# Windowed attention: the order of ScalarE's work within a quarter, and of VectorE's division and subtraction

**Profiler page.** How to read it: one execution, slowest core, us unless ns; L and a number is a source line. 1 busy time by engine, 2 the same in 40 slices (tenths; PEclk the granted TensorE clock), 3 DMA queues, 4 the chain that set the end, 5 groups by cost and what they waited for, 6 DMA issues and landing times. The chain is left out here.

```text
span 1927.2 us, 44659 instructions
## 1 busy us (share of the span) xinstructions
PE 1571.4 (82%) x15704; PEld 625.1 (32%) x15704; DVE 1369.3 (71%) x1941; ACT 1346.1 (70%) x2676; POOL 1274.2 (66%) x1400
## 2 busy tenths in 40 slices
PE   7799997969999789767777777777766697799999
PEld 2355553326555423212222222222211122233332
DVE  5788895168888632889999999999999615612111
ACT  7688887668888675867766776766665477555555
POOL 5666574065676431699999999999998614444443
PEclk9799999989999998867767667776676699899999
DMA  2011100001010000566655556665555000122232
GB/s 80 13 23 21 21 16 2 1 5 26 19 21 19 7 1 1 120 142 140 134 122 120 122 129 133 136 133 126 120 120 119 23 1 0 35 61 67 67 70 46
DMA packets 94061, 123.30 MB, mean 64 GB/s; under 512 B 51040, under 2 KB 70816, under 8 KB 93600
## 3 DMA queue, kind: packets, MB, share of 16 engines
q1 hardware_dynamic: 93856, 120.58, 28.0%
HBM read 97.30 MB, written 17.23 MB: 59 GB/s over the span
## 5 line engine op out<-in xcount | busy, mean ns | idle before, releaser
L1507 POOL TENSOR_TENSOR mb_hc<-mb_hst,mb_crep 128x396 f32<-128x396 f32 x512 | 515.6, 1025 | 40.2 <-DVE mb_hst L1463 35.5
L1463 DVE TENSOR_TENSOR_SCAN mb_hst<-mb_da,mb_carry,mb_dr 128x396 f32<-128x396 f32 x448 | 514.4, 1149 | 0.0
L1327 ACT ACTIVATE mb_da<-mb_rep,a_t 128x396 f32<-128x396 f32 x512 | 304.8, 619 | 154.3 <-DVE mb_hst L1463 147.0
L1449 DVE TENSOR_TENSOR mb_dr<-mb_rep,mb_brep 128x396 f32<-128x396 f32 x512 | 336.5, 657 | 5.5 <-issue 5.5
L1277 PE MATMUL mb_ysum<-mb_hc,pack_mamba 128*32 128x396 f32 x1024 | 160.4, 710 | 108.9 <-POOL mb_hc L1507 108.3
L508 POOL TENSOR_TENSOR at_km<-at_kf,pack_base 128x784 f32<-128x784 f32 x128 | 195.7, 1534 | 69.7 <-ACT at_kf L744 69.7
L1710 ACT ACTIVATE me_hid<-me_ps,pack_moe 128x396 f32<-128x396 f32 x256 | 137.0, 587 | 122.1 <-PE me_ps L1644 122.1
L1698 POOL TENSOR_TENSOR me_xm<-y,me_spread 128x396 f32<-128x396 f32 x128 | 119.8, 937 | 137.5 <-PE me_ps L1644 122.5
L1265 PE MATMUL mb_brep<-mb_bc,pack_mamba 32*128 32x396 f32 x256 | 157.5, 704 | 31.3 <-DVE mb_dr L1449 30.6
L240 POOL TENSOR_TENSOR cn_sq<-cn_xs 128x396 f32<-128x396 f32 x82 | 69.4, 849 | 162.8 <-DVE cn_xs L212 162.2
L772 ACT ACTIVATE at_pt<-at_tp 98x512 f32<-98x512 f32 x256 | 137.6, 589 | 16.5 <-PE at_tp L620 15.9
(11 more groups left out here) (216 smaller groups left out, 3206.6 us busy)
## 6 DMA issues: line engine op xcount, KB each, us to landing
mb_rep<-dt_rows SPq DMA_DIRECT2D x128, 396.0 KB, 6.8
mb_crep<-c_rows SPq DMA_DIRECT2D x128, 198.0 KB, 8.6
dt_rows<-mb_dtu SPq DMA_DIRECT2D x32, 396.0 KB, 2.4
me_spread<-pick_rows SPq DMA_DIRECT2D x30, 396.0 KB, 5.2
at_xw<-at_xw SPq DMA_DIRECT2D x60, 98.0 KB, 2.6
out_dram<-me_tok SPq DMA_DIRECT2D x32, 99.0 KB
tx_w<-txt_w_dram SPq DMA_DIRECT2D x12, 129.0 KB, 2.4
pack_swin<-swin_dram SPq DMA_DIRECT2D x2, 649.5 KB, 5.6
```

The lines of the kernel that those rows point to most:

```text
L1327: act.activation(da[:, g % DAB, :], rep[:, k % 2, w % 4, 0, :], ACT.Exp, scale=p["A"][:, w:w + 1]).then_inc(decay, 1)
L1449: dve.tensor_tensor(dr[g % DRB][:, :CH], rep[:, k % 2, w % 4, 1, :], brep[g4 % 2][:, :CH], ALU.mult).then_inc(driven, 1)
L1463: dve.tensor_tensor_scan(hst[:, g % HSB, :], da[:, g % DAB, :], dr[g % DRB][:, :CH], before, ALU.mult, ALU.add).then_inc(scanned, 1)
L1507: pool.tensor_tensor(hc[:, g % HCB, :], hst[:, g % HSB, :], crep[:, k % 2, w // 4, :], ALU.mult).then_inc(hc_done, 1)
```

**Starting point.**

| what | value |
|---|---|
| time, median of 3 runs | 1927.45 us (1926.4 to 1927.45) |
| profiled execution: its own time / its span | 1928.96 us / 1927.2 us |
| TensorE busy | 1571.4 us, 82% |
| VectorE busy | 1369.3 us, 71% |
| ScalarE busy | 1346.1 us, 70% |
| GpSimd busy | 1274.2 us, 66% |
| exponentials, L766 | 128 times, mean 860 ns |
| probability copies, L772 | 256 times, mean 589 ns |

**Computes.**

```python
qkv = (xw @ p['qkv_w'].T + p['qkv_b']).reshape(B_, N, 3, NH, HD).transpose(2, 0, 3, 1, 4)
q, k, v = (qkv[0], qkv[1], qkv[2])
attn = jnp.einsum('bhnd,bhmd->bhnm', q * SCALE, k)
attn = attn + p['rpb'][rpi].transpose(2, 0, 1)[None]
...
attn = jax.nn.softmax(attn, axis=-1)
o = jnp.einsum('bhnm,bhmd->bhnd', attn, v).transpose(0, 2, 1, 3).reshape(B_, N, C)
o = o @ p['proj_w'].T + p['proj_b']
...
# text, 12 layers
h = layernorm(x, ln_g[i], ln_b[i])
x = x + min_gru(h, W[i])
```

**Change tried.** On ScalarE a slot now runs: reciprocals (slots 1 and 3), the text's logarithm (slot 3), the exponential, the two probability copies, the projection copy (slot 0), the text step, the value copy and the text's affine step (slot 0), the key and query copies (slot 1). On VectorE the division comes behind the subtraction of its own quarter. Every operation and every wait is kept.

```diff
                     ahead = not is_last(c)
+                    if q % 2 == 1 and not is_first(c):
+                        reciprocals(c - 1, q // 2)
                     if q == 3:
                         text_from_bank(k, 4 * j + 3)
-                    if q == 0 and not within_first_two(c):
-                        proj_copy(j, c - 2)
-                    if q % 2 == 1 and not is_first(c):
-                        reciprocals(c - 1, q // 2)
+                    if not (is_first(c) and q == 0):
+                        exponential(*quarter_before(c, q))
                     if behind:
                         pt_copy(cb, qb, 0)
                         pt_copy(cb, qb, 1)
+                    if q == 0 and not within_first_two(c):
+                        proj_copy(j, c - 2)
+                    text_steps(k, 4 * j + q)
+                    if q == 0:
+                        vt_copy(j, c)
+                        text_affine(k, 4 * j)
                     if q == 1 and ahead:
                         k_copy(1 - j, c + 1)
-                    if not (is_first(c) and q == 0):
-                        exponential(*quarter_before(c, q))
-                    if q == 1 and ahead:
                         q_copies(1 - j, c + 1)
-                    if q == 0:
-                        vt_copy(j, c)
-                    text_steps(k, 4 * j + q)
-                    if q == 0:
-                        text_affine(k, 4 * j)
                     if q == 2:
                         text_from_bank(k, 4 * j + 1)
                     text_gates(k, 4 * j + q)
 
                 def finish():
-                    proj_copy(0, NCH - 2)
                     exponential(NCH - 1, 3)
                     pt_copy(NCH - 1, 2, 0)
                     pt_copy(NCH - 1, 2, 1)
+                    proj_copy(0, NCH - 2)
                     reciprocals(NCH - 1, 0)
@@
                     maximum(c, q)
+                    centre(c, q)
                     if q % 2 == 1 and not is_first(c):
                         divide(c - 1, q // 2)
-                    centre(c, q)
```

**Effect.** Run time went up by 0.57%.

| | before | after |
|---|---|---|
| time, median | 1927.45 us (1926.4 to 1931.56) | 1940.47 us (1937.79 to 1945.34) |
| ratio after / before | | 1.0057, 95% interval 1.0039 to 1.0074 |
| profiled execution: its own time / its span | | 1939.19 us / 1937.4 us |
| first key copy to last division, Swin block 1 + block 2 | 238.9 + 244.3 = 483.2 us | 244.9 + 251.4 = 496.3 us |

The account below looks back on a forecast made before the run. The prediction took no engine to bound the attention stretch alone, the loss lying in hand-overs between engines. From 1927.45 us it took 10.8 us for the root and added 6 us for the late division: about 1922.5 us, between 1907 and 1937.

Parts of the forecast that it names:

- The gain of the text's root: ScalarE, once per text layer: root ahead of the value copy brings reciprocals, division, value products 0.90 us earlier; 10.8 us gained.
- how many quarters pay for the late division: VectorE's division behind the subtraction: one quarter per two chunks pays half to all of 0.63 us; 6 us lost over 16 pairs.
- The 13.5 us of division waits: VectorE's largest wait, the division's for its reciprocal: nine waits, longest 2.9 us; the subtraction was to move into what remained.
- Exponentials before copies ... I count nothing: ScalarE: the reordering only shuffles work inside one quarter, since the next transposes need both; counted as nothing.
- The way to the other side: TensorE pays 0.63 us in nearly all 32 chunks (20 us), gains only 4 us: 1943 us; any slower result had chance 0.30.

**Why the prediction was wrong.**

It forecast 1922.5 us and a gain of 0.3%; the kernel takes 1940.47 us, 13.0 us more than before by the medians and 0.57% more by the ratio of the runs. The main cause of the loss is the division behind the subtraction: moved alone it took the kernel from 1928.17 to 1943.66 us (ratio 1.0081, 1.0061 to 1.0101). TensorE's next value products need the bank that the division frees. A pair of chunks is eight slots, counted here from 0, with a division in each odd one; the times are means over four pairs of the first block. In the kernel before, the division of slots 3 and 7 ended only 0.04 and 0.14 us behind TensorE's scores (12.38 against 12.34 us of the pair, 27.30 against 27.16), and the value products followed at once, so nearly all of a delay of the division reaches TensorE.

- **The gain of the text's root had the right size.** The prediction said that putting the root ahead of the value copy brings reciprocals, division and value products 0.90 us earlier in each of 12 layers, 10.8 us. With that step alone moved, the division of slot 5 ends 0.88 us earlier and everything from slot 6 on is as much ahead (the value products of slot 5 themselves only 0.55 us), the two blocks are 11.1 us shorter (483.2 to 472.1), and the kernel took 1913.4 us against 1928.17.
- **The step that failed: how many quarters pay for the late division.** The price of one was about right, 0.63 us forecast, 0.40 us measured in slot 3 and 0.62 us in slot 7 when the division alone was moved. But the prediction let one quarter in each pair of chunks pay half of it and the others a little, 0.4 us for a pair, 6 us in all. Measured were 1.02 us for a pair in the first block and 1.23 in the second, 15.2 us over both (483.2 to 498.4). The 13.5 us of division waits had been read as slack of the whole loop. They were not: of the nine, four of 2.85 us stood in slot 5, behind the text step, four of 0.33 us in slot 3, and one of 0.8 us in a slot 5 that no text step stands ahead of; a wait in slot 5 pays for nothing in slots 3 and 7. There the division had 0.33 us of wait, or none, for 0.96 us of subtraction. Two divisions of the kernel before, in slots 5 and 7:

```profile
208.33 0.36 DVE L928 TENSOR_TENSOR at_oc<-at_op,at_rc 128x196 f32<-128x196 f32 x1 [2.85 <-ACT at_rc L781]
...
214.39 0.35 DVE L928 TENSOR_TENSOR at_oc<-at_op,at_rc 128x196 f32<-128x196 f32 x1
```

  With the division late in slot 5 alone, on top of ScalarE's new order, nothing was lost (1919.82 us, against 1923.47 us with ScalarE's new order and the division everywhere in its old place).
- **"Exponentials before copies ... I count nothing" failed too.** The prediction looked at the exponential and the two probability copies, both needed by the next transposes, and overlooked that the same reordering moves the key copy 0.75 us later (its end in slot 1 from 6.78 to 7.54 us of the pair). GpSimd's masks start with the key copy, its text products stand behind the masks, and VectorE's scan behind those. ScalarE's new order alone took 1923.47 us, with the root alone it was 1913.4: about 10 us given back, 6.0 us of them in the attention blocks (472.1 to 478.1 us). Moving the key copy behind the exponential in the kernel with the root alone gave 1926.6 us (479.0 us in the blocks), and putting only the key copy ahead of the probability copies in ScalarE's new order gave 1910.77 us (466.7 us). In that last trace the pairs are 27.78 and 28.31 us against 28.23 and 28.51 with the root alone, so the rest of the new order does bring a little, some 0.2 to 0.45 us for a pair; the whole times differ by less than their intervals. The exponentials ahead of the copies are the likely source: the transposes of slot 3 stand behind a step of the text that follows both, and they start at 10.41 instead of 10.87 us of the pair. No run had the exponentials moved alone.
- **The way to the other side was named, with 1943 us**: the late division paid in nearly all chunks, and less than half of the root's gain coming through. The first half is what happened, 15.5 us paid. The second half came out near its number by another path, which is luck: 4.7 us were left of ScalarE's gains, but what swallowed them was the late key copy and not TensorE's own order. The case was given too small a weight; the waits by slot, which the trace of the kernel before holds, would have told it from the forecast.

The parts add up to 15.2 - 5.1 = 10.1 us in the attention blocks, the whole change costs 13.1 us there. Some 3 us come only from both together. By the traces about 2 us of them lie in the twelve inner pairs of the two blocks and the rest at the blocks' ends. In the whole change VectorE reaches slot 0 about 0.9 us earlier, and its subtraction there meets GpSimd's mask product; whether the 3 us are this was not tried. From the trace of the whole change, VectorE by line and shape:

```profile
L917 DVE TENSOR_TENSOR at_e<-at_e,at_mx 128x784 f32<-128x784 f32 x64 | 84.9, 1327 | 2.2
```

Before, the same 64 subtractions took 68.4 us, 1069 ns each, so 16.5 us were added to VectorE. In slot 5 the longer subtraction (1.73 us) costs nothing, as it ends 0.34 us before the division's reciprocal is there (20.68 against 21.02 us of the pair); what the longer ones in slot 0 cost is open.

**What to carry to other kernels.**

Before an operation is moved into another's wait, list that wait slot by slot: a sum of 13.5 us over nine waits says nothing of the slots where there is none, and there the engine behind the moved operation pays. An operation that frees a buffer for the bottleneck goes first; one that only feeds a later slot can follow. When several operations of one engine are reordered, follow each of them to its consumer, the small ones too: here the place of one key copy took back 11.4 us in the attention blocks of the 16.5 us that ScalarE's reordering brings without it (483.2 us before, 466.7 with the key copy early, 478.1 with it late).

**What the runs showed of the hardware.**

A VectorE subtraction with both inputs in SBUF does not run beside GpSimd's mask product; it waits inside its own duration, so the profile shows a long instruction and no idle time. In the whole change, GpSimd and then VectorE:

```profile
178.63 1.51 POOL L508 TENSOR_TENSOR at_km<-at_kf,pack_base 128x784 f32<-128x784 f32 x1
```

```profile
178.23 0.97 DVE L909 TENSOR_REDUCE at_mx<-at_e 128x16 f32<-128x784 f32 x1
179.24 1.74 DVE L917 TENSOR_TENSOR at_e<-at_e,at_mx 128x784 f32<-128x784 f32 x1
```

The product ends at 180.14, the subtraction at 180.98, 0.84 us later, where it takes 0.97 us undisturbed. So it is throughout that trace: 26 of these 64 subtractions start over 0.05 us before the end of a mask product that is running, and each ends 0.83 us behind it. The maximum (one input) kept its 0.97 us under the same product, and the subtractions that read the scores from PSUM stay at 973 to 976 ns throughout that trace. It works the other way too: with the key copy late, a 128x128 GpSimd step that started while such a subtraction ran took 1.14 us instead of 0.53 and ended 0.39 us behind the subtraction. The Trainium skill, page "SBUF — State Buffer", section "Who interferes with whom", states that a VectorE instruction with two SBUF inputs contends with a GpSimd instruction that reads SBUF, and that the order of issue decides who blocks; these rows agree.

The text's scan also has two SBUF inputs. All 12 start 0.07 us behind the start of a mask product of 1.51 us and end about 0.28 us behind its end, 1.72 us long in every run. It looks as if most of the 1.72 us were this wait; no run had a scan without a mask product beside it, so its own duration stays open.
